# A decoder layer on one core: shared feed-forward of twelve tiles kept back, first weight split, all queues reordered

### What is the reference?

```python
x = _layernorm(x + _L0_attn_ref(x, ...), axis=-1)
x = _layernorm(x + _L0_xattn_ref(x, ctx_2048, itok_BxS_0_1023, ...), axis=-1)
x = _layernorm(x + _L0_ffn_ref(x, ...), axis=-1)
return x
```

```python
scores = jax.nn.softmax(x @ gate_w.T, axis=-1)
topk_w, topk_i = jax.lax.top_k(scores, K)
topk_w = topk_w / (topk_w.sum(-1, keepdims=True) + 1e-20)
...
slot = jnp.where(rank < CAP, rank, CAP)
...
gact = jax.nn.silu(jnp.einsum('ech,ehi->eci', xg, w_gate))
mid = gact * jnp.einsum('ech,ehi->eci', xg, w_up)
eout = jnp.einsum('eci,eih->ech', mid, w_down) * wbuf[..., None]
y = jnp.zeros((T + 1, h), x.dtype).at[buf.reshape(-1)].add(eout.reshape(-1, h))[:T]
shared = jax.nn.silu(x @ sw_gate) * (x @ sw_up) @ sw_down
return (y + shared).reshape(b, s, h)
```

### What does the change do?

F_STORED falls from 8 to 4 tiles. The first weight comes in three transfers on two queues, the query and key part apart from the value part, with a semaphore for each. Two runs of small matmuls, 20 and 12, whose results nobody reads, are added at the start of TensorE's queue. The bank table and the orders of all five queues are new, and waits moved with them. The core of the diff:

```diff
...
-F_STORED = NTOK // P - 2 * F_TILES
+F_STORED = NTOK // P - 3 * F_TILES
...
-        bk_qk = bank[0]
-        bk_v = bank[2]
+        bk_qk = bank[6]
+        bk_v = bank[1]
         bk_av = bank[4]
-        bk_raw = bank[6]
-        bk_at = bank[3]
-        bk_ao = bank[7]
-        bk_in = bank[1]
-        bk_lat = bank[1]
-        bk_bo = bank[1]
-        bk_ct = bank[3]
+        bk_raw = bank[4]
+        bk_at = bank[4]
+        bk_ao = bank[2]
+        bk_in = bank[3]
+        bk_lat = bank[3]
+        bk_bo = bank[2]
+        bk_ct = bank[7]
         bk_rank = bank[0]
-        bk_rout = bank[3]
+        bk_rout = bank[6]
         bk_wvo = bank[7]
-        bk_tr = [bank[4], bank[6]]
-        bk_sa = [bank[4], bank[7], bank[5], bank[6]]
-        bk_ql = [bank[5], bank[5]]
-        bk_qx = [bank[7], bank[6]]
-        bk_sb = [bank[3], bank[6], bank[5], bank[2]]
-        bk_pt = [bank[0], bank[5], bank[4], bank[4]]
-        bk_bv = [bank[3], bank[4]]
-        bk_wqk = [bank[0], bank[6]]
-        bk_fg = [bank[5], bank[6]]
-        bk_fu = [bank[7], bank[2]]
-        bk_fd = [bank[3], bank[7]]
-        bk_dx = [bank[6], bank[1]]
-        bk_dg = [bank[0], bank[3]]
-        bk_dm = [bank[2], bank[1]]
-        bk_do = [bank[2], bank[4]]
+        bk_tr = [bank[7], bank[0]]
+        bk_sa = [bank[1], bank[5], bank[0], bank[4]]
+        bk_ql = [bank[0], bank[6]]
+        bk_qx = [bank[2], bank[7]]
+        bk_sb = [bank[5], bank[4], bank[6], bank[1]]
+        bk_pt = [bank[0], bank[5], bank[5], bank[1]]
+        bk_bv = [bank[4], bank[7]]
+        bk_wqk = [bank[5], bank[3]]
+        bk_fg = [bank[4], bank[3]]
+        bk_fu = [bank[2], bank[0]]
+        bk_fd = [bank[2], bank[5]]
+        bk_dx = [bank[1], bank[1]]
+        bk_dg = [bank[0], bank[7]]
+        bk_dm = [bank[5], bank[6]]
+        bk_do = [bank[5], bank[6]]
...
-            load(wqkv, "wqkvT", wqkv_in)
+            qkv = io["wqkvT"].rearrange(chunked, p=P)
+            eng.dma_start(wqkv[:, 0, 0:2 * CM], qkv[:, 0, 0:2 * CM]).then_inc(wqkv_in, 16)
+            eng.dma_start(wqkv[:, :, 2 * CM:3 * CM], qkv[:, :, 2 * CM:3 * CM]).then_inc(wv_in, 16)
...
+            load_ctx(0)
             load_key_weights()
-            load_ctx(0)
+            load_xT(1)
+            load_x(0)
             load_value_weights()
+            load_seg(0)
             load_out_weights()
-            load_xT(1)
-            load_seg(0)
+            load_xT(2)
             load_latent_weights()
-            load_xT(2)
-            load_x(0)
...
                 eng.wait_ge(a_qk, t + 1)
                 if not isinstance(t, int):
-                    eng.wait_ge(b_score, 4 * t - 6)
+                    eng.wait_ge(b_attT, 2 * t - 4)
+                    eng.wait_ge(c_slot, t - 3)
...
-                        eng.wait_ge(b_score, 4 * t - 5)
+                        eng.wait_ge(b_score, 4 * t - 4)
...
             def b_turn(t, g):
                 eng.wait_ge(b_weights, 4 * t + g + 1)
                 if g == 0 and not isinstance(t, int):
-                    eng.wait_ge(chain_a_rope, 2 * t + 7)
-                if g == 1 and not isinstance(t, int):
                     eng.wait_ge(a_exp, 4 * t + 12)
+                if g == 2 and not isinstance(t, int):
+                    eng.wait_ge(b_pT, 4 * t + 2)
+                if g == 3 and not isinstance(t, int):
+                    eng.wait_ge(a_v, t + 4)
                 for j in range(4):
...
+            def keep_warm(n):
+
+                for _ in range(n):
+                    eng.matmul(bk_lat[:, 0:P], ones_bf[:, :], ones_bf[:, :], start=True, stop=True)
+
+            eng.wait_ge(dve_setup, 4)
+            keep_warm(20)
+            eng.wait_ge(wqkv_in, 16 * 2)
             a_project(0)
+            eng.wait_ge(wv_in, 16)
             a_project_v(0)
+            keep_warm(12)
+            multiply_wqk()
             eng.wait_ge(chain_a_rope, 1)
-            multiply_wqk()
-            eng.wait_ge(wqk_sb, 2)
+            a_project(1)
             a_turn(0)
-            multiply_wvo(0)
-            eng.wait_ge(wvo_sb, 1)
             a_scores(0, 0)
             a_scores(0, 1)
             a_scores(0, 2)
             a_scores(0, 3)
-            a_project(1)
-            eng.wait_ge(a_exp, 4)
+            multiply_wvo(0)
             multiply_wvo(1)
             a_project_v(1)
             multiply_wvo(2)
             a_values(0)
+            multiply_wvo(3)
             a_turn_raw(0)
+            eng.wait_ge(wvo_sb, 4)
...
             with eng.Fori(5, 16) as i:
-                a_out(i - 2)
                 b_scores(i - 3)
+                a_turn(i - 1)
                 b_out(i - 4, 0)
                 b_out(i - 4, 1)
-                a_turn(i - 1)
-                a_project(i)
                 a_scores(i - 1, 0)
                 a_scores(i - 1, 1)
                 a_scores(i - 1, 2)
                 a_scores(i - 1, 3)
+                a_project(i)
                 b_input(i - 2)
-                c_turn(i - 4)
+                b_turn(i - 3, 0)
                 a_project_v(i)
                 b_latent(i - 2)
+                c_turn(i - 4)
+                b_turn(i - 3, 1)
+                b_queries_rope(i - 2, 0)
+                a_values(i - 1)
                 c_router(i - 4)
-                b_turn(i - 3, 0)
-                b_turn(i - 3, 1)
+                b_queries_latent(i - 2, 0)
                 b_turn(i - 3, 2)
-                b_queries_rope(i - 2, 0)
-                b_queries_rope(i - 2, 1)
-                b_queries_latent(i - 2, 0)
-                a_values(i - 1)
-                b_values(i - 3, 0)
                 a_turn_raw(i - 1)
                 b_turn(i - 3, 3)
+                b_queries_rope(i - 2, 1)
+                a_turn_out(i - 1)
                 b_queries_latent(i - 2, 1)
                 c_ranks(i - 4)
-                a_turn_out(i - 1)
+                a_out(i - 1)
+                b_values(i - 3, 0)
                 b_values(i - 3, 1)
...
-            eng.wait_ge(f_y, 9)
+            d_project(13)
             d_gate_up(15)
-            eng.wait_ge(d_out, 12)
-            d_project(13)
             d_turn_mid(14)
             f_gate(9)
+            d_project(14)
+            f_out(8)
+            eng.wait_ge(d_out, 15)
+            f_out(9)
+            f_upper(9)
             d_turn_mid(15)
-            d_project(14)
+            eng.wait_ge(f_y, 9)
             f_out(10)
+            d_project(15)
             eng.wait_ge(f_y, 10)
             f_out(11)
-            eng.wait_ge(d_out, 15)
-            f_upper(9)
-            d_project(15)
             f_gate(10)
-            eng.wait_ge(f_y, 12)
+            eng.wait_ge(f_y, 11)
             f_upper(10)
             eng.wait_ge(f_mid, 10)
             f_gate(11)
...
+            eng.dma_start(wqkv[:, 1, 0:2 * CM], io["wqkvT"].rearrange("(c p) n -> p c n", p=P)[:, 1, 0:2 * CM])\
+               .then_inc(wqkv_in, 16)
...
+            finish_shared(2)
+            finish_shared(3)
             f_middle(11)
             finish_shared(4)
             finish_shared(5)
             finish_stats(0)
             finish_stats(1)
+            finish_shared(6)
             finish_stats(2)
             finish_stats(3)
             finish_stats(4)
+            finish_shared(7)
             finish_stats(5)
-            finish_shared(6)
-            finish_shared(7)
...
```

More of the change, by code:

```diff
@@ L565, in _ @@
             load_slots(2)
+            store_shared(1)
             load_slots(3)
             load_slots(4)
-            load_gate_up(5)
-            store_shared(3)
[L570 to L575, removed]
+            load_slots(5)
+            load_slots(6)
+            load_gate_up(7)
+            load_down(3)
+            load_down(4)
+            store_shared(2)
@@ L576, in _ @@
+            load_gate_up(8)
+            load_down(5)
+            load_down(6)
+            store_shared(3)
+            load_gate_up(9)
             load_down(7)
             load_down(8)
-            load_gate_up(8)
-            store_shared(6)
-            store_shared(7)
             load_slots(7)
+            load_slots(8)
             load_down(9)
-            load_slots(8)
             load_slots(9)
-            load_gate_up(9)
+            load_down(10)
+            load_slots(10)
+            load_down(11)
@@ L600, in _ @@
-            load_gate_up(14)
             load_slots(14)
+            keep_input(15)
             load_slots(15)
             load_gate_up(15)
+            load_sum(0, 7)
+            load_sum(0, 2)
             load_sum(0, 3)
+            load_sum(0, 5)
+            load_sum(0, 0)
             load_sum(0, 4)
+            load_sum(1, 0)
             load_sum(0, 1)
[L607 to L610, removed]
+            load_sum(1, 1)
@@ L734, in b_queries_latent @@
                 if half == 0 and not isinstance(t, int):
-                    eng.wait_ge(b_pT, 4 * t - 2)
-                if half == 1 and not isinstance(t, int):
-                    eng.wait_ge(b_nope, 2 * t + 1)
```

(269 more changed lines are left out.)

495 lines of the change are left out of this document (227 added, 268 removed).

### Where does the old version spend its time?

One profiled execution on the slowest core, in us unless ns is written; L12 is line 12 of the kernel. 1 busy time (PEld: TensorE's weight loads), 2 busy tenths in 40 slices (PEclk: granted clock), 3 DMA queues, 4 the chain that ended last, 5 costly groups with the idle time before them and its releaser, 6 DMA issues. The chain is left out here.

```text
span 562.9 us, 16507 instructions
## 1 busy us (share of the span) xinstructions
PE 522.0 (93%) x5456; PEld 400.0 (71%) x5456; DVE 386.6 (69%) x1465; ACT 310.3 (55%) x1012; POOL 323.5 (57%) x390
## 2 busy tenths in 40 slices
PE   3889999999999999999999999999999999999950
PEld 1657687778887778878887777888776557666530
DVE  2046868897787979788797979778687542444283
ACT  1333857576584858567484857568466323322233
POOL 2566357776676858567676857666024531444344
PEclk9699999999999999999999999999999999999985
DMA  9805621111111111011101101010411037876573
GB/s 250 243 19 151 176 81 44 60 44 59 42 53 53 34 30 42 17 42 26 38 23 28 42 9 42 20 49 16 134 28 60 11 110 214 188 180 121 136 225 115
DMA packets 61603, 45.83 MB, mean 81 GB/s; under 512 B 16631, under 2 KB 60163, under 8 KB 61569
## 3 DMA queue, kind: packets, MB, share of 16 engines
q1 hardware_dynamic: 54608, 40.20, 24.9%
q0 software_dynamic: 5376, 4.36, 4.3%
q10 hardware_dynamic: 1584, 0.84, 0.6%
HBM read 29.08 MB, written 19.83 MB: 87 GB/s over the span
## 5 line engine op out<-in xcount | busy, mean ns | idle before, releaser
L1338 ACT ACTIVATE prob_b<-score_b,negmax_b 128x128 f32<-128x128 f32 x256 | 99.3, 397 | 80.8 <-DVE negmax_b L1780 80.8
L2202 POOL DMA_INDIRECT slots_dram<-row,slot_no x64 | 64.6, 1010 | 71.3 <-DVE slot_no L1855 47.8
L2142 POOL TENSOR_TENSOR qk_rs<-qk_ms,minus_half 128x16 f32<-128x16 f32 x32 | 95.1, 2973 | 2.7
L1780 DVE CUSTOM_DVE_ANT_0 score_b<-bank,mask_b 128x128 f32<-128x128 f32 x256 | 56.4, 286 | 31.2 <-PE bank L763 27.2
L792 PE MATMUL bank<-wvo,att_bT 128*128 128x256 f32 x256 | 59.7, 385 | 0.0
L792 PEld LDWEIGHTS bank<-wvo,att_bT 128*128 128x128 f32 x256 | 47.3, 190 | 7.9 <-issue 0.5
L2180 POOL TENSOR_SCALAR_AFFINE_SELECT prob_a<-prob_a 128x512 f32<-128x512 f32 x64 | 45.8, 748 | 12.3 <-ACT prob_a L1300 12.1
L2222 POOL DMA_INDIRECT y_dram<-e_out,ex x16 | 24.8, 1553 | 45.1 <-DVE e_out L1887 30.5
L1338 ACT ACTIVATION_READ_ACCUMULATOR prob_b<-score_b,negmax_b 128x1 f32 x256 | 50.0, 196 | 0.0
L1790 DVE TENSOR_TENSOR prob_b<-prob_b,rec_b 128x512 f32<-128x512 f32 x64 | 46.8, 732 | 2.2
L1345 ACT ACTIVATE prob_bT<-bank 128x512 f32<-128x512 f32 x64 | 37.0, 604 | 6.0 <-PE bank L635 4.4
(11 more groups left out here) (172 smaller groups left out, 1208.8 us busy)
## 6 DMA issues: line engine op xcount, KB each, us to landing
ew<-in_ew SPq DMA_DIRECT2D x12, 352.0 KB
slots_dram<-ex SPq DMA_DIRECT2D x16, 136.5 KB
ex<-slots_dram SPq DMA_DIRECT2D x16, 136.5 KB, 2.9
ewd<-in_ewd SPq DMA_DIRECT2D x12, 176.0 KB
xT<-in_xT SPq DMA_DIRECT2D x16, 128.0 KB, 2.1
ctxT<-in_ctxT SPq DMA_DIRECT2D x16, 128.0 KB, 2.1
x_in<-in_x SPq DMA_DIRECT2D x16, 128.0 KB
x2T_all<-x2T SPq DMA_DIRECT2D x16, 128.0 KB, 2.3
```

The lines of the kernel that those rows point to most:

```text
L1338: ins = eng.activation(prob_b[:, h, :], score_b[:, h, :], ACT.Exp, bias=negmax_b[:, h:h + 1], scale=-1.0, accum_out=den_b[:, h:h + 1])
L1780: ins = eng.tensor_tensor_reduce(score_b[:, h, :], bk_sb[g][:, P * j:P * j + P], mask_b[:, :], -SCALE_B, 3.0e38, ALU.add, ALU.min, negmax_ ...
L2142: eng.tensor_tensor(out, eps_tile, minus_half[:, 0:n], ALU.pow).then_inc(done_s, 1)
L2202: eng.indirect_dma_start(out=slots_dram[:, :], out_offset=bass.IndirectOffsetOnAxis(ap=slot_no[:, k:k + 1], axis=0), in_=row[:, :], in_off ...
```

### How long did it take before?

| | before |
|---|---|
| median of three runs | 567.98 us |
| the profiled execution's own time | 564.61 us |
| its span | 562.9 us |
| TensorE busy | 522.0 us (93%) |
| VectorE busy | 386.6 us (69%) |
| GpSimd busy | 323.5 us (57%) |
| ScalarE busy | 310.3 us (55%) |
| granted TensorE clock, mean | 0.977 |
| data moved | 45.83 MB |

### What was predicted before the run?

TensorE alone was taken to set the time from about 70 to 380 us. The sum was 567.98 - 4 (start) - 1.3 (end) + 1.5 (loop and epilogue) = 564.2 us, range 558.5 to 569.5.

### Faster or slower?

Change in run time: +0.47%.

The changed kernel takes 569.33 us (median of 16 runs, 566.54 to 572.75), the kernel before 567.14 us over its 16 runs (564.58 to 569.01). The ratio is 1.0047, 95% interval 1.0031 to 1.0062: slower by 0.5%. (It isn't the quotient of the two medians, which is 1.0039.)

A forecast was written before the change was run, and what follows sets the result against it.

The forecast's parts named there:

- 4 us won at the start: Start: earlier weight, higher clock and faster matmuls up to the first scores, counted as 4 us, not more.
- 1.3 us at the end: End: one of two feed-forward output steps moves behind the last expert's projection, so the last scatter-add begins 1.3 us sooner.
- 1.5 us of new waits in the loop: Eleven loop rounds and epilogue: four score banks' maxima must be read before self-attention scores, with hardly a margin; 1.5 us added.
- the change acts at the start and at the end only: Whole kernel: TensorE alone sets the time from about 70 to 380 us, so gains come only before and after.
- the weight land sooner: Start: the split first weight, without its value third, should land about 1.3 us sooner; fillers lift the clock before it, 1.8 us.
- 3.1 us were forecast: Start: gain on the chain projection, rope, root, scale, transposes, from the higher clock (1.8 us) and earlier weight (1.3 us).
- filling an idle gap: Start: the second projection was to fill idle TensorE time; no size of its own was given.
- all start weights have to arrive: Start: the limit on the gain, for which the forecast counted 4 us, not more.
- a new order can win nothing where TensorE is always busy: Loop: TensorE is busy 60.00 of 60 us with matmuls unchanged, so reordering can only add waits.
- strongest way to a slower kernel: Loop: shared banks make TensorE wait 0.7 us every round, 8 us, outweighing 5.3 us won: 571 us; slower given 0.17.

### Why was the prediction wrong?

**The main cause.** The change made the kernel 0.5% slower (569.33 against 567.14 us) because the new order of SyncE's DMA queue puts 30 stores of zeros ahead of the first swap of the latents, four copies of 16 KB that the first cross-attention scores need. Issuing the stores takes 16.1 us, the swap goes out at 52.64 us instead of 44.95, TensorE stands still for 7.34 us, and its clock is 0.80 from 45 to 70 us, where it was 1.00. With the zero stores put back behind the swap, and all the rest of the change kept, the kernel took 563.26 us, 0.9908 of the kernel before (interval 0.9865 to 0.995). The kernel before with its own 26 zero stores put ahead of the swap took 578.25 us, 1.0206 times as much (1.0169 to 1.0243).

**The step that failed.** The forecast was 564.2 us, from 4 us won at the start, 1.3 us at the end and 1.5 us of new waits in the loop. It held that the change acts at the start and at the end only, and made up the start from the first weight, the clock and TensorE's matmuls. That is the step that failed: of the DMA queue it looked at the start weights only, and the place of the zero stores stood in the sum at nothing. The order of the queue up to the first cross-attention scores was in the full diff (not in the part of it printed above), and so were the 4 zero stores that come with keeping twelve tiles back instead of eight. The issue lengths were in the trace of before: 16 and 10 zero stores took 14.4 us of its queue, at a place where nothing waited for them. By the issue of the thirteen stores of the changed kernel, 6.40 us, the 4 added ones are an estimated 2.0 us of the wait; that share was not tried by itself.

**The start: 4 us forecast, about none found.** The forecast had the weight land sooner and the first projection run faster, and that was right in kind. TensorE's first projection starts at 5.52 instead of 7.20 us and takes 3.37 instead of 3.75 us, so it ends 2.1 us earlier where 3.1 us were forecast. But behind it the key product (the product of the cross-attention's query and key weights) waits 3.31 us for its weight and starts at 13.73 us, as it did before (13.72 us). The second projection, which the forecast had filling an idle gap, now stands ahead of the first transposes and takes 3.73 us, again at the lower clock, so they start at 21.18 us instead of 20.10. The first output projection of the self-attention starts at 35.89 us, before at 35.49 us: the gain is gone by then. With the zero stores behind the swap the residual add behind the first tile's cross-attention starts at 83.4 us, before at 82.9 us. The forecast named the bound itself, that all start weights have to arrive, and counted the gain all the same. Of the filler matmuls no gain shows in the whole: without them and with the zero stores behind the swap the kernel took 560.12 us (0.9877, interval 0.9817 to 0.9936), against 563.26 us with them. At the start a gain does show: that first residual add came at 84.7 us without fillers, at 83.4 and 82.1 us in two traces with them. The trace without them is the shorter one all the same (a span of 560.0 against 561.5 us), because in its epilogue the clock did not fall.

**The loop: 1.5 us of waits forecast, a gain found.** From tile 2 to tile 11 the residual adds are 25.06 us apart before (134.0 to 359.5 us in nine rounds) and 24.81 us after (140.3 to 363.6 us), and 24.81 us in all four kernels with the new order. TensorE is busy 60.00 of 60 us in both, so the forecast's step that a new order can win nothing where TensorE is always busy was wrong as well: 100% busy time does not show how well the matmuls overlap. From the first tile's residual add to that of tile 11 it is 3.9 us in all. The start times of the matmuls show where: two runs of value matmuls of the cross-attention, apart before and side by side now, take 1.87 instead of 2.02 us a round, the transposes of the self-attention's result 0.66 instead of 0.84, and two runs of rope queries, side by side before and apart now, 1.88 instead of 1.79. That their neighbours are the reason was not tried by moving one pair alone. The forecast's strongest way to a slower kernel, shared banks that make TensorE wait in every round, did not come: no such wait is in the trace.

**The epilogue: a fall of the clock that was not forecast.** From the residual add of tile 11 to that of tile 15 the profiled execution takes 87.6 us, before 84.1 us. It is the clock and not the new order that costs this: in two other kernels with the same order here (one of them with 24 filler matmuls more) the clock stayed at 1.00 and the stretch took 83.0 us, 1.1 us less than before. In the changed kernel TensorE reaches the cross-attention input of the last tile early and waits 2.39 us for a norm on VectorE, which has the scores and a weighing of the tile before in front of it. Then it runs at the lower clock for a while: the same eight matmuls take 1.92 us instead of 1.06. The wait alone does not force that, as one of the two kernels with 83.0 us has the same wait of 2.39 us. With 24 filler matmuls put into the wait and the zero stores behind the swap the kernel took 558.77 us (0.9849, interval 0.9809 to 0.9889), 4.5 us below the one without these fillers; but the intervals overlap, and the kernel without any fillers had 560.12 us. So what late fillers win is not shown.

**The end: 1.3 us forecast, 0.5 us found in the profile.** The forecast took the end of the chain to be the last expert's projection and the scatter-add of 6.16 us behind it, and won 1.3 us by moving an output step of the feed-forward behind that projection. The projection does come sooner: between the residual add of tile 15 and the result of expert 15 lie 84.0 us before, 82.5 us after. But behind it the changed kernel needs 36.3 us to the end, before 35.3 us, and the other three kernels with the new order 36.8 to 37.1 us. The chain that ended last no longer runs through the scatter-add. In the changed kernel it stays on TensorE (start us, us, what):

```profile
533.57 1.30 PE bank L844 x6
...
540.02 1.73 PE bank L833 x4
541.80 0.38 SPq L492
```

The loads of the last sums (L492) go into the buffer that the feed-forward's gate and up matmuls (L822, L833) read, so they wait for the last of these. They start 8.2 us after the result of expert 15 in the changed kernel (533.6 to 541.80 us) and 7.5 us after it in the one before (527.53 to 535.00 us); the output step that was moved out from ahead of the last projection (L844) now delays them. In the kernel before, the last of those matmuls end at 534.20 us (a start at 532.48 and 1.72 us) and the scatter-add lands at 534.98 us: it was later by 0.8 us only. In the changed kernel the scatter-add is issued at 534.91 us and by the same 6.16 us would land at 541.07 us, 0.7 us ahead of the matmuls. So a shift of 1.3 us between the two paths could win no more than 0.8 us, and the forecast read the chain without the second path. Up to these loads 0.7 us are won; the rest is lost behind them, and the traces were not followed further.

**What was luck.** With the zero stores behind the swap the kernel comes to 563.26 us, close to the forecast of 564.2 us, but not by the forecast's terms. Its trace against the one before has the start 0.5 us later (4 us won were forecast), the loop 3.9 us shorter, the epilogue 2.0 us longer (1.5 us lost in both were forecast) and the way from there to the end as long as before (1.3 us won were forecast).

**The clock and the issue of DMAs.** The clock was 1.00 from 30 to 45 us, ahead of the wait of 7.34 us. Right behind the wait eight matmuls took 0.68 us that take 0.41 us from 60.10 us on; from 53 to 59 us the granted clock is 0.50, the lower of its two levels, 1.2 GHz. The Trainium skill, "TensorE: Matmul & The Clock Gate", What's actually happening, says that the gate's state follows how busy TensorE has been recently, and half of the pulses pass after idle time. The fall behind the wait of 7.34 us agrees with that; behind the waits of 2.39 us the clock fell in two traces (0.93 and 0.91 from 380 to 420 us) and stayed at 1.00 in a third.

One of these 30 stores takes the queue 0.5 us, and lands 2.4 us (128 KB, median) or 3.5 us (136.5 KB) after its issue. On DMA issue the Trainium skill, "DMA: Bandwidth & Descriptors", Issuing engines are not separate DMA queues, says that starting transfers from several engines saves only the sequencer's time to initiate them, "which is usually small relative to the DMA itself". For one store the trace agrees; but 30 in a row take 16.1 us to issue, and the four copies of 16 KB stood behind all of them.

### What carries over to other kernels?

A queue that issues in order is an engine like any other: price its instructions by their issue length in the trace, and where a diff reorders it, walk it up to the first instruction that something waits for. Stores that nobody needs soon belong behind the small copy that TensorE will need next. When a term of the sum shortens one path into a join, look for the length of the other path there, and count only the difference. And where a clock can fall in one run and not in the next, compare two kernels stretch by stretch before a difference of a few us is put down to an edit.

### What did the runs show of the hardware?

- A filler matmul is no sure way to full clock. After 20 and 12 of them at the start the granted clock from 10 to 20 and from 20 to 30 us was 0.76 and 0.90 in one kernel, 0.67 and 0.82 in another with the same start; without them it was 0.68 and 0.67, and in the kernel before 0.71 and 0.78.
- A stall on TensorE costs more than its length at times. The same wait of 2.39 us was followed by a window at a clock of 0.93 in the changed kernel and by one at 1.00 in the kernel without fillers; and over 16 runs of one kernel the mean clock varied from 0.960 to 0.973 and the time from 566.54 to 572.75 us, the shortest at the highest clock.
- A DMA of 128 rows of 1 KB keeps its issuing queue about half a microsecond: 13 took 6.40 us in the changed kernel, 9 took 4.63 us in the kernel before, and 13 took 8.00 us in the kernel with the swap first.
- TensorE busy for 60.00 of 60 us does not mean that the order of its matmuls is without effect: a round of the loop took 25.06 us in one order and 24.81 us in another, in every trace of each.
